# Graph attention with residual and layer norm: the main path walked by chunks of 512 source nodes instead of by target tiles

## What was changed

- TensorE goes by chunk: when one chunk's masks are there, all eight target tiles take it. The eight tiles of a unit stay open in four PSUM banks (two tiles to a bank), and units alternate between two sets of four banks. A matmul has 65 columns instead of 130: the high and the low part are added into the same PSUM columns, so there are twice as many matmuls.
- Gm and Lm are four slots each; a slot is free again when TensorE has used that chunk (`used`), not when a unit is over.
- ScalarE no longer copies PSUM. VectorE combines G and L straight from PSUM for a whole unit in two operations, and takes the reciprocal; the last four steps (multiply, bias, ReLU, residual) of units 0 to 6 are GpSimd's.
- VectorE makes one of four comparisons in the second and the fourth chunk of each unit from unit 1 on, where the number was 0 or 1 before.
- The scores are computed before the features, in matmuls of their own. The edge loads wait for the third part of x; they had waited for the weights. Features are copied by VectorE; their sums move to ScalarE. All of head 0's operands are GpSimd's, by four tiles, in the order of chunks.
- The head normalisation's four large steps move to GpSimd; statistics stay on VectorE.

Core of the diff (declarations, the guards and the tail's copies left out):

```diff
-DVE_SHARE = [(0, 0, 0, 0), (0, 0, 0, 0), (1, 0, 1, 0), (1, 0, 0, 0), (1, 0, 1, 0), (1, 0, 0, 0), (1, 0, 1, 0), (1, 0, 1, 0)]
-COMBINED_BY = [["pool", "pool"]] * 7 + [["pool", "dve"]]
-FINISHED_BY = [["dve", "dve"]] * 2 + [["pool", "pool"], ["pool", "dve"], ["pool", "pool"], ["pool", "pool"], ["pool", "dve"], ["dve", "dve"]]
+DVE_SHARE = [(0, 0, 0, 0)] + [(0, 1, 0, 1)] * 7
+MASK_SLOTS = 4
...
 # GpSimd
-            pool.wait_ge(we_in, 16)
-            for m in range(HALVES * Q):
+            pool.wait_ge(x_in[2], 16)
+            for m in range(7):
+                load_edges(m)
+            def finish(n):
+                pool.wait_ge(num_set, n + 1)
+                chain(G.tensor_tensor(v, v, rd[:].unsqueeze(2).to_broadcast([P, HT, HO]), ALU.mult))
+                chain(G.tensor_tensor(v, v, biasB[:, h * HO:(h + 1) * HO].unsqueeze(1).to_broadcast([P, HT, HO]), ALU.add))
+                chain(G.tensor_scalar(v, v, 0.0, None, ALU.max))
+                G.tensor_tensor(dst, v, dst, ALU.add).then_inc(fin, 1)
             pool.wait_ge(bx_done, 1)
+            for q in range(Q):
+                pool.wait_ge(h_out, 4 * q + 4)
+                chain(operands(0, 0, 4 * q, 4))
+                operands(0, 1, 4 * q, 4).then_inc(x_prep0, 1)
+                pool.wait_ge(x_prep0, q + 1)
+            load_edges(7)
             head_operands(1)
+            head_operands(2)
             pool.wait_ge(const_in, 16 * 3)
+            finish(0)
+            head_operands(3)
+            finish(1)
+            residual_in(0)
+            finish(2)
+            residual_in(1)
+            finish(3)
+            head_apply(0, 0)
+            finish(4)
+            finish(5)
+            head_apply(0, 2)
+            finish(6)
+            head_apply(1, 0)
+            head_apply(1, 2)
...
 # TensorE
-            def sums(n, t):
-                h, buf, bank = n % H, n % 2, t % 4
-                for q in range(Q):
-                    if t == 0:
-                        pe.wait_ge(gl_done, 4 * n + q + 1)
-                    for c in range(4):
-                        nc.tensor.matmul(acc[:, bank, 0:2 * E1], Gm[buf][:, q, t * P:(t + 1) * P, c],
-                                         Xh[h][:, 4 * q + c, 0:2 * E1], start=first, stop=False, skip_group_check=True)
+            def sums(n, q):
+                pe.wait_ge(gl_done, k + 1)
+                if n == 0:
+                    pe.wait_ge(x_prep0, q + 1)
+                elif n < H and q % 2 == 0:
+                    pe.wait_ge(x_prep, 2 * (n - 1) + q // 2 + 1)
+                if q == 0:
+                    wait(pe, acc_free, n - 1)
+                for t in range(HT):
+                    to = tiles[:, 8 * (n % 2) + t]
+                    for c in range(4):
+                        upper, lower = (m[:, k % MASK_SLOTS, t * P:(t + 1) * P, c] for m in (Gm, Lm))
+                        v = Xh[h][:, 4 * q + c]
+                        nc.tensor.matmul(to[:, 0:E1], upper, v[:, 0:E1], start=first, stop=False, skip_group_check=True)
+                        nc.tensor.matmul(to[:, 0:E1], upper, v[:, E1:2 * E1], start=False, stop=False, skip_group_check=True)
+                        nc.tensor.matmul(to[:, E1:2 * E1], lower, v[:, 2 * E1:3 * E1], start=False, stop=False, ...
+                        last = nc.tensor.matmul(to[:, E1:2 * E1], lower, v[:, 3 * E1:4 * E1], start=False, ...
+                    if q == Q - 1:
+                        last = nc.tensor.matmul(to[:, 0:E1], ones[:], hs[:, h, :], start=False, stop=True, skip_group_check=True)
+                    if t % 4 == 3:
+                        last.then_inc(used, 1)
...
 # VectorE
+            def evacuate(n, t0, nt):
+                dve.wait_ge(used, 8 * n + 6 + (t0 + nt) // 4)
+                chain(V.tensor_tensor(w, a[:, :, E1:2 * E1], factors, ALU.mult))
+                last = V.tensor_tensor(v, a[:, :, 0:E1], w, ALU.add)
...
+            def unit(n):
+                wait(dve, fin, n)
+                evacuate(n, 0, HT)
+                V.reciprocal(rd[:], num[:, :, HO]).then_inc(num_set, 1)
...
+            for n in range(1, UNITS):
+                compare(n, 0)
+                masks(n, 0)
...
+                compare(n, 1)
+                masks(n, 1)
+                if n >= 6:
+                    unit(n - 1)
...
+                compare(n, 2)
+                masks(n, 2)
+                if n < 6:
+                    unit(n - 1)
...
+                compare(n, 3)
+                masks(n, 3)
+                if n in (2, 4):
+                    head_stats(0, n - 2)      # begins with dve.wait_ge(fin, half * H + h0 + nh)
```

More of the change, by code:

```diff
@@ L114, in fast_pass @@
         Mt = sb("Mt", [P, HALVES, Q, HALF, 4], F8)
-        Gm = [sb(f"Gm{i}", [P, Q, HALF, 4], F8) for i in range(2)]
-        Lm = [sb(f"Lm{i}", [P, Q, HALF, 4], F8) for i in range(2)]
+        Gm = sb("Gm", [P, MASK_SLOTS, HALF, 4], F8)
+        Lm = sb("Lm", [P, MASK_SLOTS, HALF, 4], F8)
         Us = [sb(f"Us{i}", [P, HALF, 4], F8) for i in range(Q)]
@@ L218, in fast_pass @@
         gl_done = sem("gl_done")
[L219 removed]
+        used = sem("used")
         acc_free = sem("acc_free")
[L221 to L222 removed]
         var1 = sem("var1")
@@ L242, in fast_pass, with mask_words @@
         flag_set = sem("flag_set")
-        def words(t):
-            return t[:].rearrange("p q i c -> p q (i c)").bitcast(U32)
+        num_set = sem("num_set")
+        fin = sem("fin")
         def edge_words(m):
             return Mt[:, m // Q, m % Q].rearrange("p i c -> p (i c)").bitcast(U32)
+        def mask_words(t, k):
+            return t[:, k % MASK_SLOTS].rearrange("p i c -> p (i c)").bitcast(U32)
         def rows_of(t):
             return t[0].rearrange("(t p) d -> p t d", p=P)
[L256 to L264, removed]
         cmp_count = [sum(sum(c > 0 for c in DVE_SHARE[m]) for m in range(n)) for n in range(UNITS + 1)]
         ln_index = {(half, h0): half * 2 + i for half in range(HALVES) for i, (h0, _) in enumerate(LN_HEADS[half])}
-        ln1_count = {(0, 0): 1, (0, 2): 2, (1, 2): 3}
         block = ctx.enter_context(nc.Block())
@@ L276, in _ @@
         def _(sp):
[L277 to L283, removed]
+            for j in range(Q):
+                sp.dma_start(xT[:, j], x_cols[j]).then_inc(x_in[j], 16)
             sp.wait_ge(rows_set, 1)
-            sp.dma_start(rows_d, rowsS).then_inc(rows_out, 16)
+            sp.dma_start(rows_d, rowsS[:]).then_inc(rows_out, 16)
             sp.wait_ge(rows_out, 16)
@@ L317, in _ @@
[L317 to L347, removed]
+            def store(ready, value, t0, nt):
+                sp.wait_ge(ready, value)
+                sp.dma_start(rows_of(out)[:, t0:t0 + nt, :], xr[:, t0:t0 + nt, :]).then_inc(y_out, 16)
@@ L364, in _, with load_edges @@
-            for m in range(HALVES * Q):
+            def load_edges(m):
                 pool.dma_start(Mt[:, m // Q, m % Q], adj_cols[m]).then_inc(adj_in[m], 16)
[L366 to L375, removed]
@@ new lines, in _, with head_operands @@
+            pool.wait_ge(bx_done, 1)
+            for q in range(Q):
[4 more added lines that the diff above has]
+            load_edges(7)
+            def head_operands(h):
+                for g in range(2):
+                    chain(operands(h, 0, 8 * g, 8))
+                    operands(h, 1, 8 * g, 8).then_inc(x_prep, 1)
+                    pool.wait_ge(x_prep, 2 * (h - 1) + g + 1)
@@ L449, in _, with sum_features @@
+            act.wait_ge(ac_clear, 1)
+            for i in range(2):
+                act.dma_start(ac[i * HO:(i + 1) * HO, :, 2 * i:2 * i + 2], a_cols[i]).then_inc(w_in, 16)
             act.dma_start(We[:, :, 0:D], w_rows).then_inc(we_in, 16)
-            for dst, src in ((gammaB, gamma), (betaB, beta), (biasB, bias)):
-                act.dma_start(dst[:], src.rearrange("(o h) e -> o (h e)", o=1).to_broadcast([P, D])).then_inc(const_in, 16)
+            def sum_features(j):
+                act.wait_ge(x_in[j], 16)
+                junk = Gm[:, j].rearrange("p i c -> p (i c)").bitcast(F32).rearrange("p (k i) -> p k i", k=KB)
+                for kb in range(KB):
+                    last = nc.scalar.activation(junk[:, kb], xT[:, j, kb, :], ACT.Copy,
+                                                accum_out=xpart[:, kb, j:j + 1])
+                last.then_inc(x_summed, 1)
@@ L521, in _ @@
-            head_deviation(1, 0)
-            n = UNITS - 1
-            take(n, 0)
-            act.wait_ge(nm1_done, 1)
-            for i in range(LN_PAIR):
-                if i == HT:
-                    take(n, 1)
-                v = hx[:, HT + i // 2, i % 2, 0:HO]
-                last = nc.scalar.activation(v, v, ACT.Identity, bias=nm1[:, i:i + 1], scale=rs1[:, i:i + 1])
-            last.then_inc(ln1_act, 1)
-            deviation(mv[:, :, 1], rs2[:], var2, std2, 1, epsO)
-            act.wait_ge(ln1_act, 1)
@@ L534, in _ @@
-            head_deviation(1, 2)
-            take(n, 2)
-            normalise(0, 0, HT, nm_done, 1)
```

(205 more changed lines are left out.)

492 lines of the change are left out of this document (183 added, 309 removed).

## The computation

```python
h = einsum('bnd,hde->bhne', x, W)
e_src = einsum('bhne,he->bhn', h, a_src[:, 0]); e_dst = ...   # one edge type only in this data
weight = leaky_relu(e_src[..., :, None] + e_dst[..., None, :], 0.01)
weight = where(adj == 0, -1e9, weight)
dst = softmax(weight, -1) @ h + bias
out = relu(dst) + h
out = layernorm_over_64(out) * gamma + beta      # per head
y = layernorm_over_256(x + concat_heads(out))
```

## Where the time went without the edit

| what | us |
|---|---|
| median of 3 runs | 283.92 |
| the profiled execution, its own time | 283.83 |
| its span on the slowest core (cores 274.1 to 282.0) | 282.0 |
| TensorE busy, VectorE busy | 175.3 (62%), 237.7 (84%) |
| ScalarE busy, GpSimd busy | 189.6 (67%), 197.5 (70%) |
| mean granted TensorE clock, cores | 0.805 to 0.830 |
| VectorE busy in each 20 us from 80 to 240 | 18.84 to 19.84 |
| GpSimd, one of 14 operand steps of eight tiles: multiply, round, subtract (128x520) | 1.425, 1.168, 1.674 |
| GpSimd idle until Bx is there, before the first of them | 19.7 |
| TensorE's first attention matmul | at 61.55 |
| last scores taken by VectorE from the projection | at 38.14 |

### Its profile

One profiled execution on the slowest core, in us unless ns is written; L12 is line 12 of the kernel. 1 busy time (PEld: TensorE's weight loads), 2 busy tenths in 40 slices (PEclk: granted clock), 3 DMA queues, 4 the chain that ended last, 5 costly groups with the idle time before them and its releaser, 6 DMA issues. The chain is left out here.

```text
span 282.0 us, 5426 instructions; the slowest of 8 cores (274.1 to 282.0 us)
## 1 busy us (share of the span) xinstructions
PE 175.3 (62%) x2242; PEld 160.5 (57%) x2242; DVE 237.7 (84%) x384; ACT 189.6 (67%) x200; POOL 197.5 (70%) x152
## 2 busy tenths in 40 slices
PE   5499567029975963875992399649828957960000
PEld 4367342029975953874991299549818956960000
DVE  1057659999679999999999999999999999598870
ACT  0038957684997998199996959897895930916300
POOL 3300006999599999999999997999999999763000
PEclk9598687758999795999997559968986995995555
DMA  6999999999990020001000000000000000001511
GB/s 125 193 127 123 94 87 90 85 120 131 253 190 19 2 76 0 2 2 74 2 3 0 0 2 2 0 2 0 2 0 3 2 2 1 2 0 37 169 54 48
DMA packets 8095, 15.02 MB, mean 53 GB/s; under 512 B 768, under 2 KB 5632, under 8 KB 8064
## 3 DMA queue, kind: packets, MB, share of 16 engines
q0 software_dynamic: 1152, 4.19, 18.1%
q1 hardware_dynamic: 6064, 9.51, 12.6%
q10 hardware_dynamic: 848, 0.92, 1.6%
HBM read 25.04 MB, written 2.16 MB: 96 GB/s over the span
## 5 line engine op out<-in xcount | busy, mean ns | idle before, releaser
L615 PE MATMUL acc<-Xh,Gm 128*128 128x130 f16 x1024 | 139.6, 233 | 62.8 <-DVE Lm L676 30.7
L465 ACT ACTIVATE Us<-sB,dpos 128x1024 fp8e4<-128x1024 f32 x118 | 156.2, 1437 | 8.8 <-DVE sB L846 4.6
L615 PEld LDWEIGHTS acc<-Xh,Gm 128*128 128x128 fp8e4 x1024 | 107.5, 106 | 67.2 <-DVE Lm L676 32.8
L617 PE MATMUL acc<-Xh,Lm 128*128 128x130 f16 x1024 | 139.4, 235 | 0.0
L617 PEld LDWEIGHTS acc<-Xh,Lm 128*128 128x128 fp8e4 x1024 | 107.3, 105 | 0.0
L676 DVE SCALAR_TENSOR_TENSOR Lm<-Us,Mt 128x1024 uint32<-128x1024 uint32 x32 | 55.4, 1731 | 0.0
L673 DVE TENSOR_TENSOR Gm<-Us,Mt 128x1024 uint32<-128x1024 uint32 x32 | 48.2, 1505 | 5.2 <-ACT Us L465 4.0
L477 ACT COPY accS<-acc 128x520 f32<-128x520 f32 x32 | 18.0, 580 | 25.2 <-PE acc L617 14.0
L345 POOL TENSOR_TENSOR Tt<-hx,Bx 128x520 f32<-128x520 f32 x14 | 19.9, 1425 | 20.8 <-DVE Bx L840 19.7
L330 POOL TENSOR_TENSOR accS<-accS 128x520 f32<-128x520 f32 x15 | 23.6, 1575 | 7.6 <-ACT accS L477 6.8
L347 POOL TENSOR_TENSOR Xh<-Tt,Xh 128x520 f16<-128x520 f32 x14 | 23.4, 1674 | 1.2
(11 more groups left out here) (125 smaller groups left out, 240.7 us busy)
## 6 DMA issues: line engine op xcount, KB each, us to landing
Mt<-adj_cols POOLq DMA_DIRECT2D x8, 512.0 KB, 39.2
sB<-score_rows SPq DMA_DIRECT2D x6, 512.0 KB, 11.1
xT<-x_cols SPq DMA_DIRECT2D x4, 512.0 KB, 17.1
xT<-x SPq DMA_DIRECT2D x2, 1024.0 KB, 27.7
out<-xT SPq DMA_DIRECT2D x1, 1024.0 KB, 5.1
out<-xT SPq DMA_DIRECT2D x1, 512.0 KB, 3.0
out<-xT SPq DMA_DIRECT2D x2, 256.0 KB, 2.2
Lm<-w_cols ACTq DMA_DIRECT2D x1, 256.0 KB, 2.7
```

The source lines that it names most:

```text
L465: last = nc.scalar.activation(Us[q][:, :, c], sB[:, h, :], ACT.Relu, bias=dpos[:, h, 4 * q + c:4 * q + c + 1], scale=BIG, saturate=False)
L615: nc.tensor.matmul(acc[:, bank, 0:2 * E1], Gm[buf][:, q, t * P:(t + 1) * P, c], Xh[h][:, 4 * q + c, 0:2 * E1], start=first, stop=False, sk ...
L617: last = nc.tensor.matmul(acc[:, bank, 2 * E1:4 * E1], Lm[buf][:, q, t * P:(t + 1) * P, c], Xh[h][:, 4 * q + c, 2 * E1:4 * E1], start=Fals ...
```

## On the chip

The edit cost 0.71% of the run time.

| | us |
|---|---|
| before, median of 20 runs | 283.95 (280.89 to 285.93) |
| after, median of 20 runs | 285.69 (284.45 to 286.74) |
| ratio after to before, 95% interval | 1.0071 [1.0049, 1.0093] |
| the profiled execution after: span, cores | 283.5 (279.7 to 283.5) |

The kernel became 0.7% slower, so it stayed within 2%.

A forecast was written before the change was run, and what follows sets the result against it. VectorE was taken to bound the middle, with TensorE's matmuls hidden behind it. The sum was 284 - 8 (middle) - 5 (start) - 13 (tail) + 6 (wait) = 264, rounded to 263 us; range 250 to 280.

The forecast's parts named there:

- 8 us less in the middle: Between the last masks of units 0 and 7: VectorE needs some 160 us, about 8 less with small waits than 170.5.
- 5 less at the start: Ahead of unit 0's last mask: earlier scores and operands gain, but the edges set unit 0's masks, so only 5 us.
- 13 less in the tail: After the last mask: a quarter of a unit's matmuls follows, not a whole unit's; 24 to 27 us, not about 38.
- 6 given back in a wait: At unit 2's end: GpSimd prepares operands between finishes, 17 us a head; VectorE waits for `fin`, giving back about 6 us.
- small waits: In the middle: waits counted beside VectorE's some 160 us of work, together about 8 us less than before.
- VectorE to need some 160 us there: VectorE's work in the middle: masks stay at 90.6 us, comparisons and combining add, finishes and large normalisation steps leave.
- Comparisons: On VectorE in the middle: they rise from 10 to 14, about 6 us more.
- the combination from PSUM: On VectorE in the middle: combining a unit from PSUM adds about 2 us a unit, 14 us in all.
- finishes and large normalisation steps: On VectorE in the middle: the group finishes and the large normalisation steps leave, about 27 us less.
- The rival of 300 us: On TensorE: short matmuls cost as much as long ones, 30 us a unit, about 300 us; chance of slower 0.12.

## Looking back

### Why the prediction was wrong

It forecast 263 us, by a sum of 8 us less in the middle (from unit 0's last mask to unit 7's), 5 less at the start (ahead of that), 13 less in the tail (behind it) and 6 given back in a wait; the sum itself is 264. The time is 285.69 us, 1.7 more than before. In the traces the middle took 190.1 us instead of 170.5, where 168.5 were forecast; the tail took 21.8 instead of 39.3, and the start as long as before.

**Main cause.** The tail's gain was given back in the middle, through the last four steps of each unit's finish (multiply, bias, ReLU, residual), which the change makes GpSimd's for units 0 to 6. VectorE, which sets the pace, waited 21.9 us for them in the middle, where before it had no wait for GpSimd. With all finishes moved to VectorE and everything else of the change kept, the kernel took 272.88 us, 12.8 less and 4.2% faster than before.

The finishes cost VectorE in a second way: while GpSimd works, VectorE's own instructions take longer. That this counts without any wait is shown by 20 operations added to GpSimd, 32.8 us in all, in stretches in which it had no work and with nothing waiting for them: the kernel took 299.38 us, 13.7 more. This slowing is not new with the change: GpSimd was busy 157.2 us of the middle before and 132.0 after, and a pair of masks took 3.24 us on average before and 3.08 after. What is new are the waits; the slowing is why taking them away by another order returns so little.

A part stays open. With all finishes on VectorE the middle still took 176.6 to 177.5 us on seven cores and 180.4 on one, against 169.8 to 170.9 before.

**The step that failed: "VectorE waits for `fin` at unit 2's end, and I expect it to give back about 6 us there"** (`fin` is the mark that a unit is finished). The place was right and the size was not: the wait there was 13.1 us, and 8.8 more followed elsewhere. With its "small waits" the forecast left VectorE 8.5 us without work in the middle (168.5 less 160), and it was 26.2; these 17.7 us are most of the 21.6 by which the middle missed its forecast. Worse, the term was of the wrong kind. A wait was treated as time that stands by itself, and the price of GpSimd's work on VectorE's own instructions has no term in the sum. With unit 1 finished ahead of head 3's operands the wait shrank to 2.7 us and the kernel took 283.5 us, only 2.2 less: as VectorE no longer waited, it worked beside GpSimd, and a pair of masks took 4.1 us instead of 2.3. With VectorE asking for the finish a unit later, its waits for GpSimd fell by 6.8 us and the kernel took 284.05 us. The two engines' work adds up in good part, whichever of them is held.

**"VectorE to need some 160 us there" was 3.9 us too low.** It was busy 163.9 us in the middle, 164.1 before. Comparisons (5.7 us more) and the combination from PSUM (9.8, and 1.4 for reciprocals) came about as forecast, and finishes and large normalisation steps took 23.5 us with them where 27 were counted. What the sum left out were the statistics for the normalisations: 32.3 us instead of some 16, since those of the second half had moved ahead of the last mask and single small steps took up to 2.3 us each. The masks took 5.5 us less.

**The tail: mechanism right, size too small.** The term said -13 us; it was -17.5 (39.3 to 21.8). The cause named was the right one: with TensorE held back in the last unit until all four masks were there, the kernel took 297.71 us, 12.0 more. The rest is read from the two traces only: statistics and normalisation of the second half had moved ahead of the last mask, so it is partly work moved into the middle.

**The start: the 5 us did not come.** The last scores were taken at 31.4 us instead of 38.1, but unit 0's last mask ended at 64.0, before at 64.15. In the trace VectorE is kept until then by the feature copies, which now follow the scores, and by the parts of the mean. ScalarE lost time too: it stood still for 10.1 us until 37.94, for an input of the exponentials that stand between the first and the second chunk in its queue. No run tested either.

**Right:** TensorE. The rival of 300 us, that a short matmul costs as much as a long one, did not come: they start 0.0325 us apart, and VectorE waited for TensorE's sums for 2.1 us of the middle.

How GpSimd slows VectorE can be seen on one instruction: a comparison that takes 0.80 us beside an idle GpSimd took 5.21 us when it started 1.05 us into a GpSimd addition of 5.59 us, and ended 0.7 us after it. The Trainium skill, "SBUF — State Buffer", section "Who interferes with whom", says that GpSimd's only pair of SBUF ports is also VectorE's second pair, that a VectorE instruction with two SBUF inputs contends there with a GpSimd instruction that reads SBUF, and that with a VectorE instruction in a mode that uses both ports whoever issues first holds the pair for the whole instruction. The trace agrees in that the comparison ended just after the addition; whether a lock does it, no trace shows. The Trainium skill, "Perfetto Trace Analysis", section "Optimizing Scalar/DVE Operations", warns that moving work between these two engines might not help. The run with all finishes taken back to VectorE agrees, with its 12.8 us.

### What to carry to other kernels

Where VectorE sets the pace, count work given to GpSimd at a price on VectorE's time and not as hidden: here 32.8 us of it cost 13.7 us, and short finishes were cheaper on VectorE itself. A wait between the two is no measure of what removing it returns; look at how long the waiting engine's instructions take when both work. And going through the work by chunks shortens the tail by what no longer follows the last mask, here 12 us; whether the kernel gains by it depends on the engines ahead of it, which have to be priced again with all that moved onto them.

### What the runs showed of the hardware that was not expected

- Which VectorE instructions GpSimd slows differs sharply. A pair of masks took 2.3 us alone and up to 4.2 beside GpSimd, a comparison 0.80 and up to 5.21, and a step on 128x16 elements 0.17 and up to 2.3 us (the head statistics' small steps at L664, L667 and L669 sum to 18.9 us in the change's middle; one such step took 4.5 us in the run with VectorE asking a unit later). Reading two inputs of which one is PSUM took 0.69 to 0.70 us each of 14 times, with GpSimd busy at four of them, and a statistics step on 64 elements 0.20 to 0.23 us with GpSimd busy each time; 16 of them took 2.12 us, and 2.11 beside an idle GpSimd in the run with all finishes on VectorE.
- TensorE stood still with no releaser that the profile shows between 60 and 85 us, while the DMA engines were busy: at most 0.7 us at a time before, on each core once for 2.9 to 5.2 us in the change's trace, and 9.9 and 11.0 us on the slowest cores of the runs with unit 1 finished first and with all finishes on VectorE. VectorE then waited 5.0 and 5.4 us for mask slots, and in the latter run that core's span was 273.4 us, the shortest 264.2. The program has 4354 matmuls instead of 2242, and the queue that brings its instructions moved 0.59 MB instead of 0.29. That the fetch of instructions is the cause was not tried.
